# The first attention's modulation worked off among its tiles, and its projection biases added on TensorE

**Profile.** One profiled execution on the slowest core, in us unless ns is written; L12 is line 12 of the kernel. 1 busy time (PEld: TensorE's weight loads), 2 busy tenths in 40 slices (PEclk: granted clock), 3 DMA queues, 4 the chain that ended last, 5 costly groups with the idle time before them and its releaser, 6 DMA issues. The chain is left out here.

```text
span 971.1 us, 15146 instructions
## 1 busy us (share of the span) xinstructions
PE 832.6 (86%) x4568; PEld 549.7 (57%) x4568; DVE 705.3 (73%) x1368; ACT 541.2 (56%) x1160; POOL 534.7 (55%) x470
## 2 busy tenths in 40 slices
PE   5678987379998894799999999997999999997376
PEld 0657776367775672456566565653665656554145
DVE  1649999754443562989889898988898989884453
ACT  2268777433331772666666666664666666663143
POOL 2043432211223223988889888985898889883013
PEclk9979999599999795999999999998999999999699
DMA  9430000274533340466666666664666666665101
GB/s 325 186 137 2 1 2 1 75 192 142 163 99 119 101 150 11 118 157 150 156 157 152 154 154 154 156 153 97 158 150 155 155 154 156 151 153 135 60 22 65
DMA packets 91617, 120.86 MB, mean 124 GB/s; under 512 B 30416, under 2 KB 41680, under 8 KB 91536
## 3 DMA queue, kind: packets, MB, share of 16 engines
q1 hardware_dynamic: 66960, 86.31, 32.1%
q10 hardware_dynamic: 24576, 33.59, 14.2%
HBM read 42.22 MB, written 2.10 MB: 46 GB/s over the span
## 5 line engine op out<-in xcount | busy, mean ns | idle before, releaser
L1453 DVE TENSOR_REDUCE nmax<-bank 128x1 f32<-128x512 f32 x256 | 174.1, 680 | 46.7 <-PE bank L1396 45.6
L1529 ACT ACTIVATE prob<-bank,nmax 128x512 f32<-128x512 f32 x172 | 118.3, 688 | 111.5 <-DVE nmax L1453 92.4
L1590 POOL TENSOR_TENSOR prob<-prob,rinv 128x512 f32<-128x512 f32 x129 | 132.5, 1041 | 39.6 <-DVE rinv L1461 37.7
L1394 PE MATMUL bank<-xk_hi,q_hi 128*128 128x512 f32 x256 | 113.2, 442 | 17.7 <-ACT prob L1529 12.9
L1469 DVE STREAM_TRANSPOSE blk<-prob 128x512 f32<-128x512 f32 x172 | 120.1, 698 | 6.2 <-ACT prob L1544 4.9
L1394 PEld LDWEIGHTS bank<-xk_hi,q_hi 128*128 128x128 f32 x256 | 48.3, 189 | 97.8 <-issue 53.6
L1395 PE MATMUL bank<-xk_lo,q_hi 128*128 128x512 f32 x256 | 101.6, 397 | 0.0
L1396 PE MATMUL bank<-xk_hi,q_lo 128*128 128x512 f32 x256 | 100.9, 394 | 0.0
L1585 POOL TENSOR_TENSOR q_lo<-stage_a,q_hi 128x512 fp32r<-128x512 f32 x64 | 82.0, 1281 | 23.2 <-ACT q_hi L1523 23.2
L1581 POOL TENSOR_TENSOR stage_a<-stage_a 128x512 f32<-128x512 f32 x64 | 82.7, 1292 | 7.0 <-DMA stage_a<-stage_a 6.2
L1529 ACT ACTIVATE stage_a<-bank,nmax 128x512 f32<-128x512 f32 x84 | 57.7, 687 | 48.2 <-DVE nmax L1453 41.4
(11 more groups left out here) (236 smaller groups left out, 2030.0 us busy)
## 6 DMA issues: line engine op xcount, KB each, us to landing
pT<-blk SPq DMA_DIRECT2D x256, 64.0 KB, 2.0
pT<-blk ACTq DMA_DIRECT2D x256, 64.0 KB, 2.2
raw_e<-blk SPq DMA_DIRECT2D x256, 64.0 KB, 2.1
raw_e<-blk ACTq DMA_DIRECT2D x256, 64.0 KB, 2.1
raw_e<-in_wo SPq DMA_DIRECT2D x16, 512.0 KB, 4.0
stage_a<-stage_a SPq DMA_DIRECT2D x128, 64.0 KB, 2.0
wmod<-in_wmod SPq DMA_DIRECT2D x6, 1024.0 KB, 10.9
stage_a<-in_wmod SPq DMA_DIRECT2D x12, 512.0 KB, 4.9
```

Of the source, the lines that this page charges most:

```text
L1394: pe.matmul(sbk, q_hi[:, u % 2, q], xk_hi[:, 2, ks], start=True, stop=False)
L1453: dve.tensor_reduce(nmax[:, s % RING:s % RING + 1], s_bank[s % 2][:, :], AX.X, ALU.max, negate=True).then_inc(max_done, 1)
L1529: act.activation(prob[s % RING], s_bank[s % 2][:, :], ACT.Exp, bias=nmax[:, s % RING:s % RING + 1], accum_out=rsum[:, s % RING:s % RING + ...
L1590: pool.tensor_tensor(prob[s % RING], prob[s % RING], bc(rinv[:, s % RING:s % RING + 1], [P, S]), ALU.mult).then_inc(norm_pool, 1)
```

**Old kernel.**

| stretch (us from the span's start) | length | PE | DVE | ACT | GpSimd (POOL) | PE clock granted | DMA, GB/s |
|---|---|---|---|---|---|---|---|
| 0 to 24.6, loads and row products | 24.60 | 12.89 | 2.68 | 5.69 | 5.46 | 1.00 | 326 |
| 24.6 to 40, columns, norms' statistics | 15.40 | 10.41 | 11.34 | 3.94 | 0.00 | 1.00 | 194 |
| 40 to 60, gates, first tile begins | 20.00 | 11.04 | 6.91 | 5.88 | 6.73 | 0.74 | 236 |
| 60 to 80, tiles | 20.00 | 18.11 | 17.38 | 18.73 | 5.86 | 1.00 | 1 |
| 80 to 100, tiles | 20.00 | 16.92 | 19.48 | 14.47 | 7.59 | 1.00 | 3 |
| 100 to 120, tiles | 20.00 | 17.73 | 19.48 | 15.63 | 7.36 | 1.00 | 1 |
| 120 to 140, tiles | 20.00 | 16.89 | 18.88 | 16.14 | 6.69 | 0.91 | 2 |
| 140 to 160, tiles | 20.00 | 17.17 | 18.45 | 13.12 | 7.96 | 0.91 | 2 |

**Task.**

```python
mod = (_silu(L0_c) @ L0_wmod).reshape(L0_c.shape[0], 6, 1, -1)      # L0_c is 2 x 512, L0_wmod 512 x 3072
sa, ca, ga, sb, cb, gb = (mod[:, 0], mod[:, 1], mod[:, 2], mod[:, 3], mod[:, 4], mod[:, 5])
ga = (2 * (ga >= 0) - 1) * jnp.maximum(jnp.abs(ga), 0.25)
gb = (2 * (gb >= 0) - 1) * jnp.maximum(jnp.abs(gb), 0.25)
h = _layernorm(x, axis=-1) * (1 + ca) + sa                          # x is 2 x 512 x 512
q = (h @ wq.T + bq).reshape(B, S, H, D)                             # also k and v
scores = jnp.einsum('bshd,bstd->bsht', q, k) / np.sqrt(D)
probs = jax.nn.softmax(scores, axis=-1)
context = jnp.einsum('bsht,bstd->bshd', probs, v).reshape(B, S, E)
x = x + ga * context
```

**Modification.** The modulation loses its block of its own. Its rows 0 and 1 (shift and scale of this attention) are made ahead of the first tile; rows 2 and 3 come behind tile 0's projections, rows 4 and the second column product behind tile 0's scores, row 5 and the third column product inside tile 1's projections, and the four gate broadcasts in tiles 1 to 4. The clamp of the gates moves from DVE to POOL, the copies of the gates from DVE to ACT. x is loaded in two transfers ahead of the weights instead of eight behind them, and the four chunks of projection weights have a buffer each instead of two in turn. The bias is a thirteenth product into each projection (a selection matrix times the bias split in two parts), and DVE transposes keys, queries and values straight out of PSUM. For keys and queries it reads a padded view: each head's 16 columns and the next 16 behind them.

```diff
-        bank = [whole.enter_context(nc.psum_tensor(f"bank{i}", [P, 512], F32)) for i in range(8)]
+        banks = whole.enter_context(nc.psum_tensor("bank", [P, 8, 512], F32))
+        bank = [banks[:, i, :] for i in range(8)]
...
             bias0 = sb("bias0", [P, 3 * D], F32, ph)
-            qk = sb("qk", [P, 2, H0, PAD0], F32, ph)
+            bias_r = sb("bias_r", [P, 3 * D], F32R, ph)
+            pick = sb("pick", [P, P], F32R, ph)
...
+            wide0 = sb("wide0", [P, KC, 32], F32, ph)
+            mrow0 = sb("mrow0", [P, 2, D], F32, ph)
+            gabs0 = sb("gabs0", [P, 2 * KC * B], F32, ph)
+            wm0 = [raw_flat[:, n * KC * D:(n + 1) * KC * D].rearrange("p (k n) -> p k n", k=KC) for n in range(2)]
...
+            v_flat = v_bd[:, :, :, :, :].rearrange("p s n g d -> p (s n g d)")
+            raw_q = [stage[:, 0, :], stage[:, 1, :], v_flat[:, 0:3 * D], v_flat[:, 3 * D:6 * D]]
...
+            pT, k_ps, q_ps, v_ps = bank[0], bank[1], bank[3], bank[5]
+            s_bank, o_bank = (bank[2], bank[4]), bank[6:8]
+            ca_done = sem("ca_done")
+            def row_bank(j):
+                return o_bank[j % 2] if j < 4 else o_bank[(j + 1) % 2]
+            def col_bank(n):
+                return (s_bank[1], o_bank[0], o_bank[1])[n]
...
+            def padded(ps):
+                return bass.AP(ps.tensor, ps.offset, [ps.ap[0], [HD0, H0], [1, PAD0]])
...
+                    for b in range(B):
+                        sp.dma_start(x[:, b * TPB:(b + 1) * TPB, :], x_dram[:, b * TPB:(b + 1) * TPB, :]).then_inc(x_in[b], 16)
+                    load_wmod(0)
+                    load_wmod(1)
+                    for k in range(KC):
+                        sp.dma_start(raw_q[k], wsrc[:, k, :]).then_inc(raw_in[k], 16)
+                    sp.dma_start(bias0[:, :], bc(a["bqkv0"], [P, 3 * D])).then_inc(bias_in, 16)
+                    for j in range(2, 6):
+                        sp.wait_ge(row_ps, j - 1)
+                        load_wmod(j)
+                    sp.wait_ge(raw_free, KC)
                     sp.dma_start(raw_f, fsrc).then_inc(ffn_in, 16)
+                    sp.wait_ge(row_ps, 6)
...
+                    def clamp(n, g):
+                        pool.wait_ge(mod_in, n + 1)
+                        w = KC * B
+                        gg = mod3[:, g:g + KC, :].rearrange("p m b -> p (m b)")
+                        t0, t1 = gabs0[:, 0:w], gabs0[:, w:2 * w]
+                        link(pool.tensor_scalar(t1, gg, 0.0, 2.0, ALU.is_ge, ALU.mult))
+                        link(pool.tensor_scalar(t1, t1, -1.0, None, ALU.add))
+                        link(pool.tensor_tensor(t0, gg, t1, ALU.mult))
+                        link(pool.tensor_scalar(t0, t0, 0.25, None, ALU.max))
+                        link(pool.tensor_tensor(gg, t0, t1, ALU.mult))
+                        if n == 1:
+                            link(pool.tensor_scalar_add(mod3[:, CB:CB + KC, :], mod3[:, CB:CB + KC, :], 1.0))
...
+                            r, c = slice(32 * g, 32 * g + HD0), slice(32 * g, 32 * g + 32)
+                            a_ = act.activation(k_bd[r, :, c], kT[r, :, :], ACT.Copy)
...
+                    def row_copy(j):
+                        act.wait_ge(row_ps, j + 1)
+                        if j >= 2:
+                            act.wait_ge(mod_ps, j // 2)
+                        act.activation(mrow0[:, j % 2, :], row_bank(j)[:, :], ACT.Copy).then_inc(row_ev, 1)
+                    def mod_copy(n):
+                        act.wait_ge(mod_ps, n + 1)
+                        act.activation(mod[:, 2 * n * KC * B:2 * (n + 1) * KC * B], col_bank(n)[:, 0:2 * KC * B],
+                                       ACT.Copy).then_inc(mod_in, 1)
+                    def split(k):
+                        act.wait_ge(raw_in[k], 16)
+                        act.activation(wq_hi[:, k, :], raw_q[k], ACT.Copy).then_inc(split_hi, 1)
+                    act.wait_ge(const_in, 48)
+                    act.activation(cs_e[:, :], cs[:, :], ACT.Exp, scale=-1.0).then_inc(exp_c, 1)
+                    row_copy(0)
+                    row_copy(1)
+                    nrm.act_std(act)
+                    split(0)
+                    split(1)
+                    act.wait_ge(ca_done, 1)
                     nrm.act_h(act, 0, pT)
+                    split(2)
                     hv_main(0)
+                    split(3)
+                    act.wait_ge(bias_in, 16)
+                    act.activation(bias_r[:, :], bias0[:, :], ACT.Copy).then_inc(bias_hi_done, 1)
                     for t in range(TILES + 1):
                         if t >= 1:
                             exps(t - 1)
+                        if t == 1:
+                            mod_copy(1)
+                            row_copy(4)
+                            row_copy(5)
                         if t + 1 < TILES:
                             act.wait_ge(hv_lo_done, t + 1)
                             nrm.act_h(act, t + 1, pT)
                             hv_main(t + 1)
+                        if t == 1:
+                            mod_copy(2)
                         if t < TILES:
                             k_blocks(t)
                             v_blocks(t)
+                        if t == 0:
+                            row_copy(2)
+                            row_copy(3)
+                        if 1 <= t <= 4:
+                            n = t - 1
+                            act.wait_ge(gate_ps, n + 1)
+                            act.activation(gate[:, n // 2, n % 2, :], pT[:, :], ACT.Copy).then_inc(gate_done, 1)
...
+                    for j in range(2):
+                        dve.memset(s_bank[j][:, 0:HD0], 0.0)
...
+                    dve.tensor_tensor(pick[:, :], bc(ident[:, 0:1], [P, P]), bc(ident[:, KVR:KVR + 1], [P, P]), ALU.add)
...
+                    dve.wait_ge(mod_ps, 1)
+                    dve.tensor_copy(mod[:, 0:KC * B], col_bank(0)[:, 0:KC * B])
+                    dve.tensor_scalar_add(mod[:, KC * B:2 * KC * B], col_bank(0)[:, KC * B:2 * KC * B], 1.0).then_inc(ca_done, 1)
+                    for k in range(KC):
+                        dve.wait_ge(split_hi, k + 1)
+                        dve.tensor_tensor(wq_lo[:, k, :], raw_q[k], wq_hi[:, k, :].bitcast(F32),
+                                          ALU.subtract).then_inc(raw_free, 1)
+                    dve.wait_ge(bias_hi_done, 1)
+                    dve.tensor_tensor(bias_r[KVR:P, :], bias0[KVR:P, :], bias_r[KVR:P, :].bitcast(F32),
+                                      ALU.subtract).then_inc(bias_lo_done, 1)
                     def k_turn(t):
                         dve.wait_ge(qkv_ready, 3 * t + 1 + K_)
                         if t >= 1:
-                            dve.wait_ge(turned, 3 * t - 2 + K_)
-                        dve.tensor_tensor(qk[:, 1, :, 0:HD0], k_ps[:, :].rearrange("p (h d) -> p h d", d=HD0),
-                                          bias0[:, D:2 * D].rearrange("p (h d) -> p h d", d=HD0),
-                                          ALU.add).then_inc(qkv_ev, 1)
-                        dve.wait_ge(qkv_ev, 3 * t + 1 + K_)
-                        if t >= 1:
                             dve.wait_ge(kbd_done, t)
-                        dve.transpose(kT[:, :, :].rearrange("p n h -> p h n"), qk[:, 1, :, :]).then_inc(turned, 1)
+                        dve.transpose(kT[:, :, :].rearrange("p n h -> p h n"), padded(k_ps)).then_inc(turned, 1)
...
                     def q_turn(t):
                         dve.wait_ge(qkv_ready, 3 * t + 1 + Q_)
                         if t >= 1:
-                            dve.wait_ge(turned, 3 * t - 2 + Q_)
-                        dve.tensor_tensor(qk[:, 0, :, 0:HD0], q_ps[:, :].rearrange("p (h d) -> p h d", d=HD0),
-                                          bias0[:, 0:D].rearrange("p (h d) -> p h d", d=HD0),
-                                          ALU.add).then_inc(qkv_ev, 1)
-                        dve.wait_ge(qkv_ev, 3 * t + 1 + Q_)
-                        if t >= 1:
                             dve.wait_ge(s_ps, 2 * t)
-                        dve.transpose(qT[:, :, :].rearrange("p n h -> p h n"), qk[:, 0, :, :]).then_inc(turned, 1)
+                        dve.transpose(qT[:, :, :].rearrange("p n h -> p h n"), padded(q_ps)).then_inc(turned, 1)
                     def v_turn(t):
                         dve.wait_ge(qkv_ready, 3 * t + 1 + V_)
-                        if t >= 1:
-                            dve.wait_ge(turned, 3 * t - 2 + V_)
-                        dve.tensor_tensor(v_tok[:, :], v_ps[:, :], bias0[:, 2 * D:3 * D], ALU.add).then_inc(qkv_ev, 1)
-                        dve.wait_ge(qkv_ev, 3 * t + 1 + V_)
                         if t == 0:
-                            dve.wait_ge(pad_set, 3)
+                            dve.wait_ge(pad_set, 2)
                         else:
                             dve.wait_ge(vbd_done, t)
```

(107 more changed lines are left out.)

48 lines of the change are left out of this document (13 added, 35 removed).

**Forecast.** The prediction took a serial chain to bound the opening and VectorE the tiles, ScalarE close behind. Some 9 us left of the early start plus about 6 in the tiles made about 14.5 us less: 960.5 us, range 952 to 969.

**After the run.** Run time went down by 1.6%.

The changed kernel took 960.59 us (median of 4, 959.71 to 961.57) beside 975.82 us of the kernel before (median of 4, 971.03 to 977.16): a ratio of 0.9841, 95% interval 0.9815 to 0.9867, 15.2 us less. Its profiled execution took 959.71 us, with a span of 957.8 us.

The account below looks back on a forecast made before the run.

Parts of the forecast that it names:

- The first projection at 32 us: Opening: the first projection starts at about 32 us instead of 54.59, 22 to 23 us earlier.
- one serial chain: Opening up to 54.59 us: modulation weights, rows, 10.40 us of column products, four gate broadcasts of 5.88 us, copies, then tiles.
- 13.5 us given back in tiles 0 and 1: Tiles 0 and 1: moved modulation work on PE adds about 7.5 us to tile 0 and 6 to tile 1.
- 0.9 us a tile from the bias part: Attention tiles: VectorE loses 2.0 us of bias additions a tile, some 0.9 come through, about 6 us in all.
- ScalarE's chain binds at 13.1 to 13.4 us a tile: Attention tiles: ScalarE's transposes, modulation, key blocks and scores set the pace after the change, at 13.1 to 13.4 us.
- Transposes out of PSUM at twice the time: Tiles: transposes taking twice 2.09 us make VectorE 3.3 us a tile slower, ending near 992 us; chance of slower 0.05.

**Why the prediction was right in its sum, and where its steps missed.**

The prediction forecast 960.5 us and the kernel took 960.59. Its steps were a first projection 22 to 23 us earlier, 13.5 us of this given back in tiles 0 and 1, and about 6 us won by the bias part in the tiles behind. That the sum is met so closely is partly luck. In the profiled executions the three terms were 22.6, 11.2 and 5.8 us, which makes 17.2 us at the end of the attention, where the forecast had about 14.5; the medians of the two kernels differ by 15.2 us. The give-back that was forecast 2.3 us too high stands against 2 us that the traces show at the end of the attention and the medians don't.

**Main cause.** The first attention's tiles begin 22.6 us earlier, and about 12 us are given back, as PE does the moved modulation work while the first two tiles wait. With the modulation moved but the biases still added on VectorE the kernel took 961.6 us, which is 13.8 of the 15.2 us. The largest single part of the early start is that only 2 of 6 MB of modulation weights are loaded ahead of the projection weights: with 4 MB of loads put back there, and no engine given more to compute, the tiles of the changed kernel began 8.8 us later and it took 969.02 us. The other 13.8 us of the early start are read from the traces and were not taken apart by runs, except for some 2 us of the gate products and their copies: a buffer for each of the four chunks of projection weights instead of two in turn, and a first norm that no longer waits behind a block of its own.

**The first projection at 32 us: right, for reasons half wrong.** Measured 31.95. The prediction read the opening as one serial chain and put the early start down to column products (6.9 us), gate products (5.9 us) with their copies, and the wait for four weight blocks. With two thirds of the column products, the gate products and their copies left out of the kernel before, and all its loads kept, the first projection moved by 2.1 us only, from 54.59 to 52.46, and the time by 2.9. PE's work in the opening ran beside the loads and the splits of the projection weights (into a high part on ScalarE and a low part on VectorE), and did not delay the end. ScalarE in the kernel before:

```profile
32.11 0.30 ACT L195 ACTIVATE rstd<-mv,eps 128x8 f32<-128x8 f32 x1 [6.83 <-DVE mv L189]
32.31 2.84 ACT L138 ACTIVATE wqkv_hi<-stage_a 128x1536 fp32r<-128x1536 f32 x2
39.78 1.48 ACT L138 ACTIVATE wqkv_hi<-stage_a 128x1536 fp32r<-128x1536 f32 x1 [4.63 <-DMA stage_a<-in_wqkv]
43.30 1.48 ACT L138 ACTIVATE wqkv_hi<-stage_a 128x1536 fp32r<-128x1536 f32 x1 [2.04 <-DMA stage_a<-in_wqkv]
```

The first split waited for the statistics of x, which arrived last; the third and fourth waited for transfers, and these for a buffer, as no transfer moved from 30 to 36 us. The two traces split the 22.6 us in three: the first split of projection weights starts 12.1 us earlier (32.31 to 20.24; by the run with 4 MB put back these are 8.8 of it), the four splits take 2.7 us less from first to last (14.3 to 11.6, with no second use of a buffer to wait for), and from the last split to the first product it is 0.14 us instead of 8.0 (tile 0's norm now stands between the splits; the gates with their copies were some 2 of it, by the run without them). That the splits would then end last was right. Loading x first in the kernel before, and nothing else, brought nothing: ratio 1.0 (0.9976 to 1.0024).

**13.5 us given back in tiles 0 and 1: the term was too large.** Measured 11.2 between the traces (tile 0 21.5 us instead of 15.3, tile 1 17.9 instead of 12.9); with all the late modulation work left out of the changed kernel it took 948.69 us, 11.9 less, and tiles 0 and 1 were 10.8 us shorter. The prediction priced the moved work by durations of the opening, where PE ran slow: the eight instructions of a row product took 1.93 us there and 0.96 to 1.06 where PE was busy with tiles (row 4, behind a wait, again 1.93), a column product 3.54 us there and 1.84 in tile 1, a gate product 1.47 before and 1.06 in the tiles. The moved work is thus 13.5 us in the tiles (1.92 + 1.93 + 1.06 of rows, 2.57 + 1.84 of columns, 4.2 of gates), not 20.6. That the second column product also waits for ScalarE was right: 1.78 us. A term that the prediction did not have is the pace of PE behind this wait and the small products: the key projection of tile 1 took 4.51 us, at a granted clock of 0.50 up to 57 us, and 2.87 without the late work. So 10.4 us of work, 1.8 of waiting and 1.6 of slow pace cost 10.8 us; by subtraction some 3 us of it fell into time in which PE would have stood idle.

**0.9 us a tile from the bias part: half of it.** With the modulation moved and the biases still on VectorE tiles 2 to 6 took 14.17 us each, in the full change 13.69: 0.5 a tile. Tiles 0 and 1, which PE fills, took 1.4 us longer with the added products (39.45 instead of 38.05 us). So the bias part was worth 2.5 us at the end of the attention, and 1.0 between the medians, which their intervals don't separate. Put into the kernel before by itself it was worth 4.9 us (970.56, ratio 0.9953, 0.9936 to 0.997), as there VectorE sets the pace and PE has room. The two parts don't add: 13.8 and 4.9 us by themselves, 15.2 together. The step that came out as forecast, about 6 us from tile 2 on (5.8), did so with help: the forecast's 14.07 us for a tile before holds stretches at a lower PE clock. In the profiled execution of the kernel before the granted clock was 0.83 in 120 to 130 us and in 150 to 160, and those two tiles took 14.8 and 16.1 us where their neighbours took 13.9 to 14.3, some 2.7 us more; the changed kernel had 1.00 from 70 to 115 us and in each stretch of 10 us on to 150.

**ScalarE's chain binds at 13.1 to 13.4 us a tile: right in kind as far as the waits show, and a little low.** Without the late modulation work the tiles took 13.50 us. With the bias part put into the kernel before they took 13.55, and there PE waited 4.3 us in five tiles for the key blocks, ahead of which ScalarE had next to no idle time; no run shortened that chain. In the changed kernel a tile took 13.69 us. The gate products, 3.2 us on an engine that was busy 19.82 of 20 us, cost only 1.0 us from tile 2 on.

**Transposes out of PSUM at twice the time, the prediction's strongest way to a slower kernel: did not happen.** The key transpose took 2086 ns out of PSUM and 2088 out of SBUF, that of the values 1076 and 1086. By the Trainium skill ("VectorE: DVE Perf Modes", section "The TRN2 errata — SBUF-src ops pay a fixed extra latency per instruction") the fixed part is 120 cycles for a source in PSUM and 58 for one in SBUF at 0.96 GHz, which would make each some 65 ns longer, an estimate from its table. These transposes don't show it, and the measurement decides.

**What stays open.** Of the 17.2 us by which the changed kernel leads at the end of the attention in the two profiled executions, 3.9 us are lost behind it, in unchanged instructions and in many small steps. Single executions of the kernel before lie between 971 and 981 us over these runs, and the cause is not known. Nor is it settled whether the lower clock in the tiles belongs to the kernels with an emptier PE: three executions with the separate modulation block and additions on VectorE had such stretches, but the one with the modulation moved and the additions on VectorE had none from 70 to 150 us.

**What to carry to other kernels.**

Before work is moved out of an opening, find what its last wait is: here it was transfers and the splits behind them, and the bytes ahead of the first needed weights counted (8.8 us for 4 MB), while leaving out the 12.8 us of products beside them brought 2.1 us. Price moved PE work at the speed of the place it goes to, and put it where PE has slack: 10.4 us of such work cost 10.8 us in the first two tiles, with 1.6 us of it for large products that ran at half pace behind a wait and small ones, and 3.2 us cost 0.9 in the next three. Two changes that relieve different engines don't add up when the first has filled the engine that the second loads.

**What the runs showed of the hardware.**

The granted clock of the profile did not always agree with PE's pace. The timeline of the changed kernel behind its first product at 31.95 us, and two stretches (length, busy us and instructions of PE, weight loads, VectorE, ScalarE and GpSimd, then PE's granted clock, DMA share, GB/s):

```profile
32.52 0.63 PE L73 MATMUL bank<-wqkv_lo,n_h_hi 128*128 128x512 f32 x1
32.95 0.63 PE L74 MATMUL bank<-wqkv_hi,n_h_lo 128*128 128x512 f32 x1
33.37 0.63 PE L72 MATMUL bank<-wqkv_hi,n_h_hi 128*128 128x512 f32 x1
```

```profile
31.90:36.40 4.50, 4.45 (x11) 3.52 (x12) 1.70 (x1) 0.00 (x0) 3.69 (x1) 1.00 0.00 0
...
53.40:57.00 3.60, 3.60 (x12) 2.81 (x9) 0.00 (x0) 0.60 (x1) 0.08 (x1) 0.50 0.44 164
```

Products of 512 columns start 0.43 us apart here, behind 8.59 us of idle PE, and some 0.23 us apart from 37.8 us on; in the second stretch, behind a wait of 1.78 us and small products, they are again 0.43 us apart and the granted clock is 0.50, the lower level of 1.2 GHz. In the first stretch the row says 1.00. By the Trainium skill ("TensorE: Matmul & The Clock Gate", section "Wait — 56ns, not 53.3ns?") starts lie N / 1.2 GHz apart at the lower level, 427 ns for 512 columns: the trace agrees with 0.43 us in both stretches. The same page of the Trainium skill (section "Seeing it yourself") warns that the clock's events in a trace can be unreliable; the row with 1.00 beside starts 0.43 us apart agrees with that. So PE's durations in the opening are taken at half pace although the rows there say full speed (a row product of eight instructions took 1.93 us, and 0.96 to 1.06 later), and this made the prediction's price of the moved work too high.
